# Layer 0 of a four-layer cross-attention kernel: pair-wise loads and a new order of the first transfers

## The chip, the cores and the metric

One Trainium2 chip, eight cores, one program on all of them. Each core has 4 of the 32 batches and its own copy of all weights; the cores exchange nothing. The metric is the device time of the slowest core in microseconds.

## The reference

Four cross-attention blocks run one after the other on `x` (32 x 64 x 256) against the same context `ctx` (32 x 64 x 256). What matters here is layer 0 and the first products of layer 1:

```python
Mn = conv1x1(Wn, bn, inorm(x))
Mm = conv1x1(Wm, bm, inorm(ctx))
A  = softmax(einsum('bct,bcs->bts', Mn, Mm))
Ml = conv1x1(Wl, bl, ctx)
x  = conv1x1(Wo, bo, einsum('bcs,bts->bct', Ml, A)) + x
# layer 1
kh = ctx @ wk + bk
vh = ctx @ wv + bv
```

`inorm` takes mean and variance over the 256 features of a token. In layer 0 the 64 tokens are the channels that are mixed (`Wn` and the like are 64 x 64), and the 256 features are what attends. Layer 1's keys (16 heads of 128) depend on the context alone, not on layer 0.

## The kernel before, in words

A core's 4 batches lie as 2 pairs of 128 tokens (`PAIRS` = 2), a token to a partition: `x_res` and `ctx_tok` are 128 x 2 x 256. `ctx_f` is the context turned, features on the partitions, as the keys and values of layers 1 and 2 want it. `w0` holds the four 64 x 64 matrices of layer 0 on a block diagonal, `cols` all bias columns (88 KB), `w_vo` the product of two of the matrices, made on TensorE at the start.

The big weights of layer 1 and of the MLPs come as a stream of 40 blocks of 512 KB (`STREAM`, issued by SyncE at L277 into a ring of six). Each block is split into a rounded high half (`high`, ScalarE, L607) and the rest (`low`, GpSimd at L320, but VectorE at L749 for block 0), and TensorE makes three products for one. The order of work on each engine is written out by hand in `STEPS`, `SCALAR_STEPS`, `VECTOR_STEPS` and `POOL_STEPS`; an engine runs its list in order and waits on semaphores, so a waiting instruction holds up all that stands behind it.

The start, engine by engine:
- SyncE issues `x_res` whole (L272), `w0` (L273), then the stream and, in between, small rows of values. ScalarE issues `ctx_tok` whole (L658), `ctx_f` (L659), `cols` (L660). These are two DMA queues.
- VectorE waits for `ctx_tok` and takes the statistics of both pairs (L754), waits for `x_res` and does the same, and aggregates all four (L757). GpSimd adds epsilon (L312) and raises to the power -0.5 (L314), once for all four. VectorE then normalizes, pair 0 first (L763). Behind that it copies `w_vo` (L916), waits for `cols` and copies layer 1's bias columns into the keys' place (`k_sb`, L918), adds the bias of the mixes (L921), makes the context's low half (`split`, L777) and block 0's low half (L749), then takes the maxima of the scores (L925).
- ScalarE waits for `ctx_f`, makes the context's high half `ctx_hi` (L665), then block 0's high half (`high(0)`, L607), then waits for `cols` and adds the other bias of the mixes (L730, `l0_mix`).
- TensorE warms up on the identity (L548), multiplies `w0` (L494), does four more warming products, then in this order: `l0_mix` of pair 0 and 1 (L499), `l0_scores` of pair 0 and 1 (L508), the first block of layer 1's keys (L387), the values of layer 0, more keys, and so on. The first keys block needs `ctx_hi`, the low half of the context and both halves of block 0.

Of the kernel before, what the change touches and what calls it, by code (L numbers as in the profile page):

```python
# [8 lines left out]
ALU = mybir.AluOpType  # L9
# [165 lines left out]
def phase_first(nc, A, G):  # L175
    q_scale = float(K1) ** -0.5
    with Mem(nc, "first", G.psum) as m:
# [42 lines left out]

        w0_in, x_in, ctx_in, ctxf_in, cols_in, rows_in = m.sem_list(
            "w0_in x_in ctx_in ctxf_in cols_in rows_in")
        ident_step, v_in, v_apart, v_kept, v_spread_in, x_opened, ctx_high, ctx_split = m.sem_list("ident_step v_in v_apart v_kept v_spread_in x_opened ctx_high ctx_split")
# [45 lines left out]
        with nc.Block() as block:  # L269
            @block.sync  # L270
            def _(sp):
                sp.dma_start(G.x_res[:, :, :], A["x_tok"]).then_inc(x_in, 16)  # L272
                sp.dma_start(w0[:, :, :], A["w0"]).then_inc(w0_in, 16)  # L273
                for n in range(len(STREAM)):
                    if n >= RAW_RING:
# [27 lines left out]
            def _(pool):  # L303
# [6 lines left out]
                pool.wait_ge(half_made, 1)  # L310
                pool.wait_ge(mv_done, 2 * PAIRS)
                pool.tensor_scalar(rstd[:, :], mv[:, :, 1], 1e-5, None, ALU.add).then_inc(eps_added, 1)  # L312
                pool.wait_ge(eps_added, 1)
                pool.tensor_tensor(rstd[:, :], rstd[:, :], G.minus_half[:, 0:2 * PAIRS], ALU.pow).then_inc(rstd_done, 1)  # L314
                def low(n):
# [6 lines left out]
                for step in POOL_STEPS:  # L322
# [16 lines left out]
                    if step[0] == "norm":  # L339
                        n = step[2]  # L340
                        pool.wait_ge(xm_done, PAIRS * (n + 1))
                        if n:
                            pool.wait_ge(xn_done, PAIRS * n)
                        pool.tensor_scalar(x_rstd[:, :], x_mv[:, :, 1], 1e-5, None, ALU.add).then_inc(eps_added, 1)
                        pool.wait_ge(eps_added, n + 2)
                        pool.tensor_tensor(x_rstd[:, :], x_rstd[:, :], G.minus_half[:, 0:PAIRS], ALU.pow).then_inc(xr_done, 1)
                        pool.wait_ge(xr_done, n + 1)
                        pool.wait_ge(x_means_turned, n + 1)
                        pool.tensor_tensor(x_minus_shift[:, :], x_minus_mean[:, :], x_rstd[:, :], ALU.mult).then_inc(x_shifts_made, 1)
# [23 lines left out]
            def _(pe):  # L373
# [138 lines left out]
                def l0_values():  # L512
                    pe.wait_ge(ctx_in, 16)
                    for p in range(PAIRS):
                        for sh in range(2):
                            pe.matmul(y_ps[:, p, sh, :], ctx_tok[:, p, sh * P:sh * P + P], w_vo[:, :], start=True, stop=True)
                    pe.wait_ge(cols_in, 16)
                    pe.matmul(bias_ps, w0[:, 3, :], col(G, "bias0", 2), start=True, stop=True).then_inc(y_psum, 1)
# [80 lines left out]
            def _(act):  # L599
# [57 lines left out]

                act.dma_start(ctx_tok[:, :, :], A["ctx_tok"]).then_inc(ctx_in, 16)  # L658
                act.dma_start(G.ctx_f[:, :, :], A["ctx_f"]).then_inc(ctxf_in, 16)  # L659
                act.dma_start(G.cols[:, :], A["cols"]).then_inc(cols_in, 16)  # L660

# [81 lines left out]
            def _(dve):  # L743
# [6 lines left out]

                for i, (tokens, arrived) in enumerate(((ctx_tok, ctx_in), (G.x_res, x_in))):
                    dve.wait_ge(arrived, 16)
                    for p in range(PAIRS):
                        dve.bn_stats(stats[:, PAIRS * i + p, :], tokens[:, p, :]).then_inc(stats_done, 1)  # L754
                for n in range(2 * PAIRS):
                    dve.wait_ge(stats_done, n + 1)
                    dve.bn_aggr(mv[:, n, :], stats[:, n, :]).then_inc(mv_done, 1)  # L757
                dve.wait_ge(rstd_done, 1)
                dve.wait_ge(mv_done, 2 * PAIRS)
                for p in range(PAIRS):  # L760
                    for i, tokens in ((1, G.x_res), (0, ctx_tok)):
                        n = PAIRS * i + p
                        dve.tensor_scalar(normed0[:, 1 - i, p, :], tokens[:, p, :], mv[:, n, 0:1], rstd[:, n:n + 1],  # L763
                                          ALU.subtract, ALU.mult).then_inc(normed0_done, 1)
                for step in VECTOR_STEPS:
# [148 lines left out]
                    if kind == "l0_weights":  # L914
                        dve.wait_ge(w_vo_psum, 1)
                        dve.tensor_copy(w_vo[:, :], weight_ps).then_inc(w_vo_done, 1)  # L916
                        dve.wait_ge(cols_in, 16)
                        dve.tensor_copy(k_sb[:, :, :, T:KP], col(G, "bias_k", 0, H1).unsqueeze(2).unsqueeze(3).to_broadcast([P, H1, NB, 1]))  # L918
                    if kind == "l0_mix":
                        dve.wait_ge(mix_psum, n + 1)  # L920
                        dve.tensor_scalar(mix[:, n, 1, :], mix_ps[n][1], col(G, "bias0", 1), None, ALU.add).then_inc(mix_dve, 1)  # L921
                    if kind == "l0_scores":
                        dve.wait_ge(s0_psum, n + 1)
# [704 lines left out]
```

## Time and profile before

| | us |
|---|---|
| median of 3 runs | 234.85 (234.16 to 236.66) |
| the profiled execution | 234.6 |
| its longest core span (core 6) | 233.0 |
| its shortest core span (core 5) | 230.6 |
| busy on core 6: TensorE, VectorE, ScalarE, GpSimd | 214.2, 146.5, 127.4, 119.0 |

The profile is of one execution. A span is from a core's first to its last instruction; the time of an execution also has what lies around it (here 1.6 us). TensorE is busy for 92% of the span. The rows that the prediction uses stand in their own section; in a timeline row the columns are start, duration, engine, line, operation and tiles, and in brackets the idle time before it and what ended it. A row with a count (x8) merges instructions that follow one another. `psum` names every PSUM tile, `first_w` is `w0`, `g_keys_place` is `k_sb`, `g_normed` is the normalized input of layer 0.

### The profile page before, as it was taken

To read this page: it belongs to the slowest core of one execution; us is meant where nothing else is said; L and a number is where in the kernel's file an instruction comes from. 1 tells how busy PE (TensorE), PEld (TensorE's weight loads), DVE (VectorE), ACT (ScalarE), POOL (GpSimd) and SP (SyncE) were. 2 spreads that over 40 slices of the span, in tenths; PEclk is the share of its full clock that TensorE was granted. 3 is DMA by queue.
4 is the path that set the end of the run, shared out by engine and by line. 5 is a ranking of instruction groups with operands and counts; after the bars stand their busy time and mean duration, and the time that the engine had idled before them with its cause. 6 is when DMAs were issued, how large, how long until landed. Compare 5 with 4: busy or idle time off the path is not lost. (4 is left out here: it accounts for less than half of the span.)

```text
span 233.0 us, 5249 instructions; the slowest of 8 cores (230.6 to 233.0 us)
## 1 busy us (share of the span) xinstructions
PE 214.2 (92%) x2118; PEld 191.6 (82%) x2118; DVE 146.5 (63%) x299; ACT 127.4 (55%) x235; POOL 119.0 (51%) x86
## 2 busy tenths in 40 slices
PE   7689999998999999999999999799776899789994
PEld 7569887897999999889898999589655777577994
DVE  0589667416666655784668764555279786997371
ACT  2359946266957466646774465659157213652540
POOL 4263999943448367994576765760370068201100
PEclk9999999999999999999999999999999999999999
DMA  5995975279342776899355113200000000000001
GB/s 115 295 321 206 276 257 183 90 217 323 110 167 90 185 178 160 160 267 341 127 183 180 27 68 98 85 0 3 1 0 0 3 3 1 3 4 3 0 3 45
DMA packets 9883, 27.82 MB, mean 119 GB/s; under 512 B 1697, under 2 KB 3074, under 8 KB 9602
## 3 DMA queue, kind: packets, MB, share of 16 engines
q1 hardware_dynamic: 9426, 26.86, 38.6%
q10 hardware_dynamic: 432, 0.61, 1.1%
q8 instruction: 17, 0.28, 0.5%
q14 instruction: 8, 0.07, 0.1%
HBM read 27.19 MB, written 0.28 MB: 118 GB/s over the span
## 5 line engine op out<-in xcount | busy, mean ns | idle before, releaser
L320 POOL TENSOR_TENSOR g_w_lo<-g_w_raw,g_w_hi 128x1024 fp32r<-128x1024 f32 x35 | 84.0, 2420 | 43.6 <-ACT g_w_hi L607 43.6
L607 ACT ACTIVATE g_w_hi<-g_w_raw 128x1024 fp32r<-128x1024 f32 x40 | 41.5, 1064 | 3.3 <-PE psum L400 2.5
L419 PE MATMUL psum<-g_w_hi,first_ot_hi 128*128 128x256 f32 x80 | 23.4, 292 | 0.0
L419 PE MATMUL psum<-g_w_hi,first_ot_lo 128*128 128x256 f32 x80 | 22.6, 282 | 0.0
L419 PE MATMUL psum<-g_w_lo,first_ot_hi 128*128 128x256 f32 x80 | 22.5, 281 | 0.0
L852 DVE SCALAR_TENSOR_TENSOR first_ot_lo<-psum,g_cols,first_ot_hi 128x256 fp32r<-128x256 f32 x32 | 13.3, 476 | 7.7 <-ACT first_ot_hi L708 7.7
L631 ACT ACTIVATE first_q_sb<-psum,g_cols 128x256 f32<-128x256 f32 x32 | 13.2, 474 | 7.9 <-PE psum L387 7.9
L387 PE MATMUL psum<-first_feat_hi,g_w_hi 128*128 128x256 f32 x80 | 16.6, 289 | 0.0
L387 PE MATMUL psum<-first_feat_hi,g_w_lo 128*128 128x256 f32 x80 | 16.0, 281 | 0.0
L387 PE MATMUL psum<-first_feat_lo,g_w_hi 128*128 128x256 f32 x80 | 15.9, 281 | 0.0
L488 PE MATMUL psum<-first_pt,g_values_place 128*128 128x128 f32 x128 | 15.7, 276 | 0.1
L708 ACT ACTIVATE first_ot_hi<-psum,g_cols 128x256 fp32r<-128x256 f32 x32 | 13.0, 486 | 4.4 <-PE psum L488 4.3
L419 PEld LDWEIGHTS psum<-g_w_hi,first_ot_hi 128*128 128x128 f32 x80 | 15.1, 189 | 0.2
L788 DVE TENSOR_SCALAR g_keys_place<-psum,g_cols 128x128 f32<-128x128 f32 x32 | 9.0, 344 | 10.0 <-PE psum L387 10.0
L488 PEld LDWEIGHTS psum<-first_pt,g_values_place 128*128 128x128 f32 x128 | 14.9, 192 | 0.3 <-issue 0.3
L419 PEld LDWEIGHTS psum<-g_w_lo,first_ot_hi 128*128 128x128 f32 x80 | 15.1, 188 | 0.0
L419 PEld LDWEIGHTS psum<-g_w_hi,first_ot_lo 128*128 128x128 f32 x80 | 15.1, 188 | 0.0
L821 DVE TENSOR_TENSOR g_values_place<-psum,first_v_spread 128x512 f32<-128x512 f32 x16 | 11.0, 688 | 6.4 <-PE psum L400 6.1
L387 PE MATMUL psum<-first_ctx_hi,g_w_hi 128*128 128x256 f32 x64 | 13.4, 291 | 1.0 <-DVE g_w_lo L749 0.9
L691 ACT ACTIVATE psum<-psum 128x520 f32<-128x520 f32 x8 | 4.7, 588 | 16.0 <-DVE psum L836 16.0
L400 PE MATMUL psum<-g_w_hi,first_ctx_hi 128*128 128x512 f32 x32 | 13.2, 414 | 0.2 <-DVE g_values_place L821 0.2
L387 PEld LDWEIGHTS psum<-first_feat_hi,g_w_hi 128*128 128x128 f32 x80 | 12.3, 188 | 0.8 <-issue 0.4
(213 smaller groups left out, 544.7 us busy)
## 6 DMA issues: line engine op xcount, KB each, us to landing
g_w_raw<-in_stream SPq DMA_DIRECT2D x40, 512.0 KB, 5.1
first_v_spread<-v_rows SPq DMA_DIRECT2D x2, 1024.0 KB, 6.9
g_wq<-in_wq SPq DMA_DIRECT2D x2, 256.0 KB
g_wo<-in_wo SPq DMA_DIRECT2D x2, 256.0 KB
first_o_rows<-in_o_rows SPq DMA_DIRECT2D x1, 384.0 KB, 5.9
first_ctx_tok<-in_ctx_tok ACTq DMA_DIRECT2D x1, 256.0 KB, 5.9
g_x_res<-in_x_tok SPq DMA_DIRECT2D x1, 256.0 KB, 5.7
g_ctx_f<-in_ctx_f ACTq DMA_DIRECT2D x1, 256.0 KB, 8.0
```

The lines of the kernel that those rows point to most:

```text
L320: pool.tensor_tensor(lo, G.w_raw[:, n % RAW_RING, :], hi.bitcast(F32), ALU.subtract).then_inc(G.low_by_pool, 1)
L387: mm = pe.matmul(fill_ps[f % 2][:, i * TOK:(i + 1) * TOK], w, x, start=(t == 0), stop=(t == 3 * KT - 1))
L400: mm = pe.matmul(fill_ps[f % 2], x, w, start=(k == 0 and t == 0), stop=(k == KT - 1 and t == 2))
L419: mm = pe.matmul(o_ps[:, p, :], x, w, start=(step[2] == 0 and first + f == 0 and p == 0 and t == 0), stop=final)
L488: mm = pe.matmul(c_ps[:, h, :, u, :], v_sb[:, g, u, h * K1:(h + 1) * K1], pt[:, n % 2, h, u, :, :].rearrange("p r t -> p (r t)"), start=Tr ...
L607: act.activation(halves(n)[0], G.w_raw[:, n % RAW_RING, :], ACT.Copy).then_inc(G.w_high, 1)
L631: last = act.activation(q_sb[:, n % 2, h, :], fill_ps[f % 2][:, i * TOK:(i + 1) * TOK], ACT.Identity, bias=col(G, "bq", a * H1 + HG * g + h))
L691: act.activation(s_two, s_two, ACT.Exp, scale=q_scale).then_inc(exp_done, 1)
L708: last = act.activation(ot_hi[:, j % 2, h, :], c_ps[:, h, :, :, :].rearrange("p r u t -> p (r u t)"), ACT.Identity, bias=col(G, "bias_v", ...
L788: last = dve.tensor_scalar(turned_batches(k_sb[:, h, :, 0:T])[:, u], fill_ps[f % 2][:, at:at + P].rearrange("p (r t) -> p r t", t=T), col( ...
L821: dve.tensor_tensor(v_sb[:, n, p, :], fill_ps[f % 2], v_spread[:, n * HG * K1:(n + 1) * HG * K1], ALU.add).then_inc(fill_moved[f % 2], 1)
L852: last = dve.scalar_tensor_tensor(ot_lo[:, j % 2, h, :], c_ps[:, h, :, :, :].rearrange("p r u t -> p (r u t)"), col(G, "bias_v", a * H1 + ...
```

## The change

It splits the transfers of `x_res` and `ctx_tok` by pair, each with its own semaphore. SyncE now issues pair 0 of `x`, `w0`, pair 1 of `x`, then the stream. ScalarE issues pair 0 of the context, `cols`, pair 1 of the context and last `ctx_f`. VectorE takes the statistics pair by pair (context, then x), aggregates after each pair, and normalizes both pairs behind that; GpSimd makes the reciprocal deviations of a pair at a time. TensorE's layer 0 values wait for the context by pair. The copy of the bias columns into `k_sb` (L918) moves from behind `w_vo`'s copy to behind the second mix; the wait for `cols` stands at the mixes.

```diff
--- before.py
+++ after.py
@@ -218,8 +218,8 @@
         prob0_ts = [prob0_t, prob0_t1]
...
-        w0_in, x_in, ctx_in, ctxf_in, cols_in, rows_in = m.sem_list(
-            "w0_in x_in ctx_in ctxf_in cols_in rows_in")
+        w0_in, ctxf_in, cols_in, rows_in = m.sem_list("w0_in ctxf_in cols_in rows_in")
+        x_in, ctx_in = ([m.sem(f"{n}{p}") for p in range(PAIRS)] for n in ("x_in", "ctx_in"))
         ident_step, v_in, v_apart, v_kept, v_spread_in, x_opened, ctx_high, ctx_split = m.sem_list("ident_step v_in v_apart v_kept v_spread_in x_opened ctx_high ctx_split")
...
         x_means_turned, x_shifts_made = m.sem_list("x_means_turned x_shifts_made")
@@ -269,8 +269,9 @@
         with nc.Block() as block:
...
             def _(sp):
-                sp.dma_start(G.x_res[:, :, :], A["x_tok"]).then_inc(x_in, 16)
+                sp.dma_start(G.x_res[:, 0, :], A["x_tok"][:, 0, :]).then_inc(x_in[0], 16)
                 sp.dma_start(w0[:, :, :], A["w0"]).then_inc(w0_in, 16)
+                sp.dma_start(G.x_res[:, 1, :], A["x_tok"][:, 1, :]).then_inc(x_in[1], 16)
                 for n in range(len(STREAM)):
...
                         wait_block(sp, G, n - RAW_RING)
@@ -308,10 +309,11 @@
                 pool.memset(G.minus_half[:, :], -0.5).then_inc(half_made, 1)
...
                 pool.wait_ge(half_made, 1)
-                pool.wait_ge(mv_done, 2 * PAIRS)
-                pool.tensor_scalar(rstd[:, :], mv[:, :, 1], 1e-5, None, ALU.add).then_inc(eps_added, 1)
-                pool.wait_ge(eps_added, 1)
-                pool.tensor_tensor(rstd[:, :], rstd[:, :], G.minus_half[:, 0:2 * PAIRS], ALU.pow).then_inc(rstd_done, 1)
+                for p in range(PAIRS):
+                    pool.wait_ge(mv_done, 2 * p + 2)
+                    pool.tensor_scalar(rstd[:, 2 * p:2 * p + 2], mv[:, 2 * p:2 * p + 2, 1], 1e-5, None, ALU.add).then_inc(eps_added, 1)
+                    pool.wait_ge(eps_added, p + 1)
+                    pool.tensor_tensor(rstd[:, 2 * p:2 * p + 2], rstd[:, 2 * p:2 * p + 2], G.minus_half[:, 0:2], ALU.pow).then_inc(rstd_done, 1)
                 def low(n):
...
                     if n < len(BLOCKS) and not SPLIT_BY_VECTOR[n]:
@@ -342,7 +344,7 @@
                         if n:
...
                         pool.tensor_scalar(x_rstd[:, :], x_mv[:, :, 1], 1e-5, None, ALU.add).then_inc(eps_added, 1)
-                        pool.wait_ge(eps_added, n + 2)
+                        pool.wait_ge(eps_added, PAIRS + n + 1)
                         pool.tensor_tensor(x_rstd[:, :], x_rstd[:, :], G.minus_half[:, 0:PAIRS], ALU.pow).then_inc(xr_done, 1)
...
                         pool.wait_ge(x_means_turned, n + 1)
@@ -510,8 +512,8 @@
                     mm.then_inc(s0_psum, 1)
...
                 def l0_values():
-                    pe.wait_ge(ctx_in, 16)
                     for p in range(PAIRS):
+                        pe.wait_ge(ctx_in[p], 16)
                         for sh in range(2):
...
                     pe.wait_ge(cols_in, 16)
@@ -655,9 +657,10 @@
                         last.then_inc(fill_moved[f % 2], 1)
...
-                act.dma_start(ctx_tok[:, :, :], A["ctx_tok"]).then_inc(ctx_in, 16)
+                act.dma_start(ctx_tok[:, 0, :], A["ctx_tok"][:, 0, :]).then_inc(ctx_in[0], 16)
+                act.dma_start(G.cols[:, :], A["cols"]).then_inc(cols_in, 16)
+                act.dma_start(ctx_tok[:, 1, :], A["ctx_tok"][:, 1, :]).then_inc(ctx_in[1], 16)
                 act.dma_start(G.ctx_f[:, :, :], A["ctx_f"]).then_inc(ctxf_in, 16)
-                act.dma_start(G.cols[:, :], A["cols"]).then_inc(cols_in, 16)
...
@@ -748,18 +751,18 @@
                         dve.wait_ge(G.w_high, n + 1)
...
-                for i, (tokens, arrived) in enumerate(((ctx_tok, ctx_in), (G.x_res, x_in))):
-                    dve.wait_ge(arrived, 16)
-                    for p in range(PAIRS):
-                        dve.bn_stats(stats[:, PAIRS * i + p, :], tokens[:, p, :]).then_inc(stats_done, 1)
-                for n in range(2 * PAIRS):
-                    dve.wait_ge(stats_done, n + 1)
-                    dve.bn_aggr(mv[:, n, :], stats[:, n, :]).then_inc(mv_done, 1)
-                dve.wait_ge(rstd_done, 1)
-                dve.wait_ge(mv_done, 2 * PAIRS)
                 for p in range(PAIRS):
+                    for i, (tokens, arrived) in enumerate(((ctx_tok, ctx_in), (G.x_res, x_in))):
+                        dve.wait_ge(arrived[p], 16)
+                        dve.bn_stats(stats[:, 2 * p + i, :], tokens[:, p, :]).then_inc(stats_done, 1)
+                    for n in (2 * p, 2 * p + 1):
+                        dve.wait_ge(stats_done, n + 1)
+                        dve.bn_aggr(mv[:, n, :], stats[:, n, :]).then_inc(mv_done, 1)
+                for p in range(PAIRS):
+                    dve.wait_ge(rstd_done, p + 1)
+                    dve.wait_ge(mv_done, 2 * p + 2)
                     for i, tokens in ((1, G.x_res), (0, ctx_tok)):
-                        n = PAIRS * i + p
+                        n = 2 * p + i
                         dve.tensor_scalar(normed0[:, 1 - i, p, :], tokens[:, p, :], mv[:, n, 0:1], rstd[:, n:n + 1],
...
                 for step in VECTOR_STEPS:
@@ -914,11 +917,12 @@
                     if kind == "l0_weights":
...
                         dve.tensor_copy(w_vo[:, :], weight_ps).then_inc(w_vo_done, 1)
+                    if kind == "l0_mix":
                         dve.wait_ge(cols_in, 16)
-                        dve.tensor_copy(k_sb[:, :, :, T:KP], col(G, "bias_k", 0, H1).unsqueeze(2).unsqueeze(3).to_broadcast([P, H1, NB, 1]))
-                    if kind == "l0_mix":
                         dve.wait_ge(mix_psum, n + 1)
                         dve.tensor_scalar(mix[:, n, 1, :], mix_ps[n][1], col(G, "bias0", 1), None, ALU.add).then_inc(mix_dve, 1)
+                        if n:
+                            dve.tensor_copy(k_sb[:, :, :, T:KP], col(G, "bias_k", 0, H1).unsqueeze(2).unsqueeze(3).to_broadcast([P, H1, NB, 1]))
                     if kind == "l0_scores":
```

## Rows read from the trace of the kernel before

**Rows 1.** Span and granted clock, three of the eight cores
```profile
core 5: 230.6 us, clock 0.999
...
core 6: 233.0 us, clock 1.000
...
core 7: 231.1 us, clock 1.000
```

**Rows 2.** Timeline, first matmul of the keys on cores 5, 6, 7
```profile
13.83 0.47 PE L387 MATMUL psum<-first_ctx_hi,g_w_hi 128*128 128x256 f32 x2 [0.21 <-DVE g_w_lo L749]
...
15.51 0.48 PE L387 MATMUL psum<-first_ctx_hi,g_w_hi 128*128 128x256 f32 x2 [0.88 <-DVE g_w_lo L749]
...
14.23 0.50 PE L387 MATMUL psum<-first_ctx_hi,g_w_hi 128*128 128x256 f32 x2
```

**Rows 3.** Timeline of core 6, layer 0 up to the first keys block
```profile
7.31 0.73 DVE L754 BATCH_NORM_STATS2 first_stats<-g_x_res 128x6 f32<-128x256 f32 x2
...
8.83 1.05 POOL L314 TENSOR_TENSOR first_rstd<-first_rstd,g_minus_half 128x4 f32<-128x4 f32 x1
...
9.91 0.41 DVE L763 TENSOR_SCALAR g_normed<-g_x_res,first_mv,first_rstd 128x256 f32<-128x256 f32 x1 [1.59 <-POOL first_rstd L314]
...
10.71 1.99 PE L499 MATMUL psum<-g_normed,first_w 128*128 128x256 f32 x8 [0.39 <-DVE g_normed L763]
...
11.41 0.21 DVE L918 COPY g_keys_place<-g_cols 128x64 f32<-128x64 f32 x1
...
12.74 0.48 DVE L921 TENSOR_SCALAR first_mix<-psum,g_cols 128x256 f32<-128x256 f32 x1 [0.38 <-PE psum L499]
...
14.15 1.21 DVE L749 TENSOR_TENSOR g_w_lo<-g_w_raw,g_w_hi 128x1024 fp32r<-128x1024 f32 x1
```

**Rows 4.** Timeline of core 6, ScalarE ahead of layer 0's mixes
```profile
9.23 0.72 ACT L665 ACTIVATE first_ctx_hi<-g_ctx_f 128x256 fp32r<-128x256 f32 x2 [5.81 <-DMA g_ctx_f<-in_ctx_f]
...
10.50 1.06 ACT L607 ACTIVATE g_w_hi<-g_w_raw 128x1024 fp32r<-128x1024 f32 x1 [0.54 <-DMA g_w_raw<-in_stream]
```

**Rows 5.** Timeline of core 7, from block 0's high half to scores
```profile
10.83 1.06 ACT L607 ACTIVATE g_w_hi<-g_w_raw 128x1024 fp32r<-128x1024 f32 x1 [2.67 <-DMA g_w_raw<-in_stream]
...
11.79 0.82 ACT L730 ACTIVATE first_mix<-psum,g_cols 128x256 f32<-128x256 f32 x2
...
12.30 2.00 PE L508 MATMUL psum<-first_mix 64*128 64x256 f32 x16 [1.46 <-ACT first_mix L730]
```

**Rows 6.** DMA issues of core 6: KB each, us to landing
```profile
g_ctx_f<-in_ctx_f ACTq DMA_DIRECT2D x1, 256.0 KB, 8.0
...
first_w<-in_w SPq DMA_DIRECT2D x1, 256.0 KB, 7.7
...
g_cols<-in_cols ACTq DMA_DIRECT2D x1, 88.0 KB, 9.3
```

**Rows 7.** Timeline of core 6, the issues of w0 and of the columns
```profile
1.18 0.42 SPq L273 DMA_DIRECT2D first_w<-in_w  x1
...
1.65 0.45 ACTq L660 DMA_DIRECT2D g_cols<-in_cols  x1
```

**Rows 8.** DMA totals of core 6, 4 to 8 and 8 to 12 us
```profile
DMA packets 357, 0.71 MB, mean 178 GB/s; under 512 B 42, under 2 KB 60, under 8 KB 357
...
DMA packets 556, 1.30 MB, mean 326 GB/s; under 512 B 84, under 2 KB 254, under 8 KB 556
```

**Rows 9.** Timeline of core 6, the power on 128x2
```profile
31.71 0.72 POOL L346 TENSOR_TENSOR first_x_rstd<-first_x_rstd,g_minus_half 128x2 f32<-128x2 f32 x1
```

**Rows 10.** Lines of TensorE, 1 to 5 and 5 to 8 us: busy us, mean ns
```profile
L548 PE MATMUL psum<-g_ident 128*128 128x128 f32 x16 | 3.8, 429 | 1.5 <-POOL g_ident L306 1.5
...
L548 PE MATMUL psum<-g_ident 128*128 128x128 f32 x20 | 2.6, 288 | 0.0
```

**Rows 11.** Timeline of core 6, second keys block and its low half
```profile
14.23 3.38 POOL L320 TENSOR_TENSOR g_w_lo<-g_w_raw,g_w_hi 128x1024 fp32r<-128x1024 f32 x1 [0.77 <-ACT g_w_hi L607]
...
19.45 0.48 PE L387 MATMUL psum<-first_ctx_hi,g_w_hi 128*128 128x256 f32 x2
```

## The prediction

> **What bounds the kernel now.** I read the spans of the cores first, then on each core the time of the first matmul of layer 1's keys, then the timeline back from there. Spans differ by 2.4 us, core 5 being the shortest and core 6 the longest, at one granted clock [rows 1]. The first keys matmul starts at 13.83 us on core 5, 15.51 on core 6, 14.23 on core 7 [rows 2]. Span less start: 216.8, 217.5, 216.9. The other five cores lie between these two ends. So everything from the first keys block on takes about 217.1 us whatever came before, and the time of the kernel is the latest start of the keys plus that. The change touches what lies ahead of the keys, so its worth is the shift of that start on the latest core, as long as nothing behind it moves.
>
> On core 6 the start is set by VectorE. Its last statistics start at 7.31, GpSimd's power ends at 9.88, four normalizations run from 9.91, TensorE's mixes from 10.71, VectorE's second mix starts at 12.74, block 0's low half at 14.15, and the keys wait for that one [rows 2, 3]. ScalarE is done early there: context's high half at 9.23 to 9.95, block 0's high half at 10.50 [rows 4]. On core 7, whose first transfers landed earlier, ScalarE sets it: block 0 landed at 10.83, the high half was made, the first mix followed at 11.79, the scores at 12.30, the keys at 14.23 [rows 2, 5]. So two chains compete, and the change moves both.
>
> **The change, part by part.**
>
> *Pair 0 early.* Both transfers of pair 0 land sooner, but VectorE takes pair 1's statistics before it normalizes pair 0 (the two loops are one behind the other). So nothing of pair 0 passes VectorE before pair 1 of x is there, and pair 1 of x is queued behind `w0`. Pair 0's statistics and its power are hidden in that wait; the early landing itself gains nothing.
>
> *Where pair 1 of x lands.* x and `w0` are the same 512 KB on SyncE's queue as before, and their last byte came at 1.18 + 7.7 = 8.88 [rows 6, 7]. Now x's second half is that last byte. Beside it ScalarE's queue has by then moved 128 + 88 + 128 = 344 KB in place of 512, so 168 KB less are ahead of it. At the two rates that the trace shows around there, 178 and 326 GB/s [rows 8], these are 0.94 and 0.52 us: it lands at 7.9 to 8.4, and I take 8.2. Smaller packets may cost it some of that; the upper bound is no gain at all, 8.9.
>
> *VectorE's chain from there.* Before, 2.60 us passed from the start of the merged pair of statistics (7.31) to the first normalization (9.91); the last single one began half the pair's 0.73 later, at 7.67, so 2.24. The power now works on 128x2, 0.72 in place of 1.05 [rows 3, 9], so 1.91. Pair 1's first normalization starts at 8.2 + 1.9 = 10.1 (pair 0's, which need nothing more, fill that wait). The second ends some 0.74 later (0.33 from start to start, 9.91 to 10.24, and 0.41 for it), at 10.85. Pair 1's mix takes half of 1.99 [rows 3], so VectorE's second mix starts at about 11.9. From there to the keys it was 15.51 - 12.74 = 2.77, and the copy of the bias columns, 0.21 [rows 3], now stands in between: it was cheap where it stood, ahead of the wait for the first mix, and is on the path now. 11.9 + 2.8 + 0.2 gives 14.9 for the keys by this chain; in general it is the landing of x's second half plus 6.7.
>
> *ScalarE's chain.* `ctx_f` goes last on its queue, so it lands where `cols` did, behind the same 600 KB: 1.65 + 9.3 = 10.95 [rows 6, 7], in place of 9.2. From the other side: when x's second half is there (8.2), 512 KB of block 0 and 256 KB of `ctx_f` remain, 768 KB at 326 GB/s [rows 8], 2.4 us, so 10.6. Block 0 alone landed at 10.50 [rows 4], which is the lower end if `ctx_f` gets ahead of it; the upper end, with half of another block in between (256 KB, 0.8 us), is 11.7. I take 10.95. ScalarE must then make `ctx_hi` (0.72, which before lay in the wait for block 0 and cost nothing) and only then `high(0)` and the mixes. From the start of `high(0)` to the keys core 7 shows 14.23 - 10.83 = 3.40 [rows 2, 5]. Sum: 10.95 + 0.72 + 3.40 = 15.07. VectorE's low half of block 0 can begin when `high(0)` ends, 12.73, and is off this path.
>
> *`cols` early.* It takes away a wait at the mixes that some cores had; they now wait for `high(0)` on ScalarE anyway, so it is worth nothing by itself.
>
> *The rest.* One more issue on SyncE (0.42 [rows 7]) puts the stream's issues back, but block 0 stands behind 512 KB in its queue for several us longer than that: nothing, and 0.4 us if the queue were empty. ScalarE's fourth issue precedes a table load, both over long before 9 us. GpSimd's two added small instructions lie in its wait. Behind the start: the second keys block needed a low half that ended at 14.23 + 3.38 = 17.6 and began at 19.45 [rows 11]; 1.8 us of slack hold a shift of some tenths, and the maxima and exponentials follow the scores and low half as before. I count no change in the 217.1.
>
> *Sum.* The later of the two chains, 15.07 against 14.9, is 15.1 on core 6, before 15.51: 0.4 us less. The early cores lose: core 5's keys go from 13.83 to nearly the same 14.8 to 15.1, but 15.1 + 217.5 stays the longest. The profiled execution took 234.6 (span 233.0 and 1.6 around it), so it would be 234.2; the median of the runs shown is 0.25 above the profiled one, so I say 234.4.
>
> **TensorE's clock.** The warming products take a mean of 429 ns from 1 to 5 us and 288 ns from 5 to 8 us, the lower and the higher of its two levels (1.2 and 2.4 GHz), while the granted clock reads 1.00 throughout [rows 1, 10]; it rose after steady work. An idle stretch of 1.46 us ahead of core 7's scores did not bring it down: they took 2.00 us for 16 records [rows 5]. After the change TensorE waits longer there. Core 7's mixes ended at 12.30 - 1.46 = 10.84 before and should end no later now, while its scores start at 10.95 + 0.72 + (12.30 - 10.83) = 13.1: 2.3 us of idling or more, longer than what these rows show as harmless.
> The Trainium skill (TensorE: Matmul & The Clock Gate, Part 1) says that an idle TensorE falls back to half its clock until it has worked again; the trace shows the rise after work, and no row of it a fall. By that rule the scores and first keys would run at the lower level, which is the third rival below; by the rows I count on the higher one.
>
> **The rivals.**
> 1. *The features land late (slower).* If `ctx_f` is held up by the stream, ScalarE's chain moves one for one. It decides from a landing of 15.51 - 4.12 = 11.4 on. At 12.0, the next block wholly in between (1.6 us behind 10.5), the keys start at 16.1, 0.6 us later than now: 235.4. For it: `cols`, with a third of the bytes, landed later than block 0. Against: the bytes ahead are the same.
> 2. *Both land early.* `ctx_f` by 9.8 and x's second half by 7.9: then block 0's landing at 10.50 gates, keys at 10.5 + 3.4 = 13.9 by ScalarE and 14.6 by VectorE, which is 0.9 us less: 233.9, and 233.2 if VectorE's side is earlier still. For it: on its own queue only 344 KB stand ahead of `ctx_f`. Against: `ctx_f`, which ends the first 512 KB of that queue now, was there at 9.23 [rows 4], and 88 KB more came at 10.95.
> 3. *The clock falls in the new gap.* The scores' 2.0 us become 4.0, and the keys behind lose half a us per us until it rises: 2 to 3.5 us on the cores that idle longest, whose keys would start at 17 or later: about 237.
> 4. *The change does not move the start*, since x's second half lands where `w0` did: 8.88 + 6.7 = 15.6: 234.9.
>
> **How the numbers follow.** The forecast of 234.4 has 0.5, its own range being 233.8 to 234.9; no movement (234.9) 0.15, features late 0.17, both early 0.12, the clock 0.06. The range is 233.1 to 236.2: below, both landings at their early ends; above, the late features with a us more, and the clock's case left out. A measurement of this kernel can tell about 1%, 2.3 us, from no change. Faster than that would need the keys at 13.2 on every core, ahead of block 0's 10.50 + 3.40: 0.02. Slower needs the clock's case or features at 13.4: 0.07. Within 1%: 0.91.
>
> **What would show it.** Right: on the latest cores the keys start at 14.8 to 15.3, ScalarE's `ctx_hi` waits for `ctx_f` until about 10.9 and runs right ahead of `high(0)`; the starts of the eight cores lie closer together than the present 1.7 us; VectorE waits for pair 1 of x at about 8.2 before any normalization; spans less starts stay 216.8 to 217.5. Wrong: scores of over 2.0 us (clock), a keys start set by VectorE's low half at 15.5 or more, `ctx_f` at 11.4 or later, or a remainder other than 217.

## The result, and the profile after

The change takes 236.03 us (234.28 to 238.73, 22 runs) against 234.41 us (233.52 to 237.51, 22 runs) before: a ratio of 1.0052, 95% interval 1.0030 to 1.0074. The median is higher by 1.6 us, where 0.4 us faster was forecast. Every ratio here is of fast runs alone, which leaves out those over 1.5% above the kernel's fastest (two of the change, three of e2 below, all with a fallen clock) and the few over 250 us, which are in none of the counts and medians of cores either. The time is inside the stated range and under the 1% that was called measurable, but these runs resolve half a per cent, and the sign was wrong.

The profiled execution took 236.1 us. The spans of the cores, with the granted clock of TensorE over the whole core:

```profile
core 2: 234.5 us, clock 0.985
...
core 4: 234.0 us, clock 0.991
core 5: 231.8 us, clock 1.000
```

The other five cores lie between 232.3 and 233.7 at 1.000. Before, no core of the profile was under 0.999 and the longest was 233.0 [rows 1]. So the two longest cores are the two whose clock fell. The page's row of the granted clock, tenths in 40 slices, has one digit that is not a 9, the third slice (11.7 to 17.6 us):

```profile
PEclk9959999999999999999999999999999999999999
```

The windows of core 2 say when (columns: stretch, TensorE's busy time, weight loads, VectorE, ScalarE, GpSimd, then granted clock, DMA share, GB/s):

```profile
10.00:11.00 1.00, 0.83 (x4) 0.38 (x2) 0.74 (x3) 0.00 (x0) 0.22 (x1) 1.00 1.06 313
11.00:12.00 1.00, 0.96 (x4) 0.77 (x4) 0.58 (x2) 0.38 (x2) 0.00 (x0) 0.81 1.00 319
12.00:13.00 1.00, 0.59 (x2) 0.00 (x0) 0.30 (x1) 1.00 (x3) 0.00 (x0) 0.50 1.03 271
...
17.00:18.00 1.00, 1.00 (x6) 0.59 (x3) 0.58 (x2) 1.00 (x6) 0.68 (x1) 0.50 0.94 340
18.00:19.00 1.00, 1.00 (x8) 1.00 (x8) 0.96 (x4) 0.48 (x3) 0.00 (x0) 0.77 0.92 272
19.00:20.00 1.00, 1.00 (x11) 1.00 (x10) 1.00 (x3) 0.41 (x2) 0.00 (x0) 1.00 0.83 260
```

0.50 of the clock, the lower of its two levels, from 12 to 18 us. What TensorE did before is in its timeline, on core 2:

```profile
6.97 0.39 PE L496 MATMUL psum<-first_w 128*128 128x128 f32 x2
7.19 1.06 PE L550 MATMUL psum<-g_ident 128*128 128x128 f32 x8
9.70 1.13 PE L501 MATMUL psum<-g_normed,first_w 128*128 128x256 f32 x4 [1.45 <-DVE g_normed L766]
11.04 1.54 PE L501 MATMUL psum<-g_normed,first_w 128*128 128x256 f32 x4 [0.21 <-DVE g_normed L766]
13.70 3.78 PE L510 MATMUL psum<-first_mix 64*128 64x256 f32 x16 [1.11 <-ACT first_mix L733]
17.41 0.79 PE L389 MATMUL psum<-first_ctx_hi,g_w_hi 128*128 128x256 f32 x2
```

and, for comparison, on core 5, whose clock stayed up:

```profile
7.16 1.06 PE L550 MATMUL psum<-g_ident 128*128 128x128 f32 x8
9.34 1.13 PE L501 MATMUL psum<-g_normed,first_w 128*128 128x256 f32 x4 [1.12 <-DVE g_normed L766]
10.69 1.13 PE L501 MATMUL psum<-g_normed,first_w 128*128 128x256 f32 x4 [0.22 <-DVE g_normed L766]
12.63 2.00 PE L510 MATMUL psum<-first_mix 64*128 64x256 f32 x16 [0.81 <-ACT first_mix L733]
14.87 0.47 PE L389 MATMUL psum<-first_ctx_hi,g_w_hi 128*128 128x256 f32 x2 [0.23 <-DVE g_w_lo L752]
```

Both run out of work: `w0` and its warming products (L496, L550) are over by 8.3 us, and the mixes (L501), now in two groups of four, wait for VectorE. On core 2 the waits are 1.45, 0.21 and 1.11 us, and the second mix and the scores (L510) run slow: 1.54 for 1.13, and 3.78 for 2.00, as in [rows 5]. The keys then wait for TensorE itself; by ScalarE's chain (12.24 below, plus 3.40) they could have begun at 15.64, so the fall cost 1.8 us. Before, the mixes came as one group of eight, behind 0.39 us of idling on core 6 [rows 3] and at most 1.54 on any core; now as two groups (on core 4, the other that fell, the slow first half runs into the second), behind up to 2.54 us there. The median over the eight cores rose from 0.35 to 1.0 us. The length of this wait alone doesn't decide: core 0 waited 2.00 us and kept its clock, and core 2 lost it behind 1.45, less than the 1.54 that did no harm before.

What VectorE and ScalarE waited for, core 2:

```profile
8.02 0.43 DVE L757 BATCH_NORM_STATS2 first_stats<-first_ctx_tok 128x6 f32<-128x256 f32 x1 [3.06 <-DMA first_ctx_tok<-in_ctx_tok]
8.37 0.41 DVE L757 BATCH_NORM_STATS2 first_stats<-g_x_res 128x6 f32<-128x256 f32 x1
...
10.26 0.41 DVE L766 TENSOR_SCALAR g_normed<-g_x_res,first_mv,first_rstd 128x256 f32<-128x256 f32 x1 [0.61 <-POOL first_rstd L316]
```

and ScalarE on the same core:

```profile
11.62 0.72 ACT L668 ACTIVATE first_ctx_hi<-g_ctx_f 128x256 fp32r<-128x256 f32 x2 [7.71 <-DMA g_ctx_f<-in_ctx_f]
12.24 1.04 ACT L609 ACTIVATE g_w_hi<-g_w_raw 128x1024 fp32r<-128x1024 f32 x1
```

VectorE idles 3.06 us for the second half of the *context*; x's second half, which the forecast watched, is picked up right behind it. Over the eight cores x's is taken at 8.0 to 9.5 us. The first halves' statistics ran at about 4 us and were used by nothing until then. `ctx_hi` waits for `ctx_f` until 10.6 to 11.7 us.

The first keys matmul starts at 14.87 us (core 5) to 17.41 us (core 2), and span less start is 216.9 to 217.6 on all eight cores, as before.

One profile doesn't say how often the clock falls. The granted clock that each run lists for each core does: under 0.997 on 43 of 176 core runs of the change (24%), and on 27 of 904 (3.0%) of the kernel before, over its runs beside the experiments. The median span of the change's cores is 232.3 us with no fall, 234.0 at about 0.993 and 235.5 at about 0.985. The slowest of eight decides: at 24% a core, 1 - 0.76^8 = 89% of runs should have a fall (19 of 22 had one); at 3.0%, 22% (26 of 113 had).

### The profile page after: what moved, and what is told of

Its sections match the earlier page's. It is cut to its first block and busy times, and to the rows that moved or that the text cites. A ratio compares the mean times of both kernels' runs of the same rounds, so it can differ in the third digit from the quotient of the medians.

```text
span 234.5 us, 5256 instructions; the slowest of 8 cores (231.8 to 234.5 us)
## 1 busy us (share of the span) xinstructions
PE 216.2 (92%) x2118; PEld 192.9 (82%) x2118; DVE 146.5 (62%) x299; ACT 127.3 (54%) x235; POOL 118.9 (51%) x88
## 5 line engine op out<-in xcount | busy, mean ns | idle before, releaser
L421 PEld LDWEIGHTS psum<-g_w_hi,first_ot_hi 128*128 128x128 f32 x80 | 15.1, 188 | 0.3
L421 PEld LDWEIGHTS psum<-g_w_lo,first_ot_hi 128*128 128x128 f32 x80 | 15.1, 189 | 0.0
L421 PEld LDWEIGHTS psum<-g_w_hi,first_ot_lo 128*128 128x128 f32 x80 | 15.1, 188 | 0.0
L389 PE MATMUL psum<-first_ctx_hi,g_w_lo 128*128 128x256 f32 x64 | 13.0, 284 | 0.0
```

What stands on the lines that cost most here:

```text
L389: mm = pe.matmul(fill_ps[f % 2][:, i * TOK:(i + 1) * TOK], w, x, start=(t == 0), stop=(t == 3 * KT - 1))
L421: mm = pe.matmul(o_ps[:, p, :], x, w, start=(step[2] == 0 and first + f == 0 and p == 0 and t == 0), stop=final)
```

## The experiments

For each kernel: the ratio to the kernel before in the same job with its 95% interval, core runs with a fallen clock, and the median span of cores without a fall (before: 231.6 us, 3.0%).

| kernel | ratio | falls | core without fall |
|---|---|---|---|
| the change | 1.0052 (1.0030 to 1.0074) | 43 of 176 | 232.3 |
| e1_fill | 1.0048 (1.0014 to 1.0082) | 4 of 88 | 232.7 |
| e2_compute_only | 0.9978 (0.9942 to 1.0015) | 7 of 96 | 231.4 |
| e3_transfers_only | 1.0143 (1.0118 to 1.0169) | 28 of 40 | 233.2 |
| e4_before_no_gap | 1.0031 (1.0005 to 1.0058) | 10 of 88 | 231.5 |
| e5_fill_wait | 1.0011 (0.9982 to 1.0040) | 1 of 96 | 232.5 |
| e6_compute_wait | 0.9955 (0.9933 to 0.9978) | 1 of 88 | 231.2 |
| e7_before_wait | 0.9984 (0.9955 to 1.0013) | 2 of 88 | 231.7 |
| e8_change_wait | 1.0040 (1.0013 to 1.0066) | 22 of 96 | 232.4 |
| e9_halves_first | 1.0000 (0.9970 to 1.0030) | 1 of 96 | 232.7 |
| e10_halves_first_cols_last | 1.0007 (0.9975 to 1.0038) | 0 of 96 | 232.9 |
| e11_compute_wait_fill | 0.9957 (0.9929 to 0.9986) | 0 of 88 | 231.2 |
| e12_mixes_first | 0.9990 (0.9953 to 1.0026) | 3 of 96 | 232.0 |
| e13_x_halves | 1.0002 (0.9968 to 1.0036) | 7 of 88 | 232.0 |
| e14_ctx_order | 1.0107 (1.0068 to 1.0146) | 42 of 56 | 233.6 |

**Is it the idling, and which half of the change brings it?** e1 keeps TensorE at work in the gaps of the change:

```diff
-WARMING, WARMING_GAP = 17, 4
+WARMING, WARMING_GAP = 17, 9
                     if kind == "l0_mix":
                         l0_mix(n)
+                        if n:
+                            keep_busy(2)
```

> The changed kernel with more warming products on TensorE and nothing else: nine in place of four behind w0's product, two behind the second mix. Theory C (the clock: TensorE idles ahead of the mixes and of the scores, on some cores its clock falls to half for 2 to 7 us, and the slowest core is one of these): no core has a granted clock under 0.998 in a fast run, the time is that of the changed kernel's runs without a fall, 234.3 to 234.8, ratio to before 0.998 to 1.003. Theory L (the late landings of x's second half and of the context's features alone make the kernel slower): the time stays at 235.5 to 236.2, ratio 1.004 to 1.007, whatever the clock reads.

e2 takes the change's order of the computation with the transfers of before:

```diff
-                sp.dma_start(G.x_res[:, 0, :], A["x_tok"][:, 0, :]).then_inc(x_in[0], 16)
+                sp.dma_start(G.x_res[:, :, :], A["x_tok"]).then_inc(x_in[0], 16)
                 sp.dma_start(w0[:, :, :], A["w0"]).then_inc(w0_in, 16)
-                sp.dma_start(G.x_res[:, 1, :], A["x_tok"][:, 1, :]).then_inc(x_in[1], 16)
...
-                act.dma_start(ctx_tok[:, 0, :], A["ctx_tok"][:, 0, :]).then_inc(ctx_in[0], 16)
-                act.dma_start(G.cols[:, :], A["cols"]).then_inc(cols_in, 16)
-                act.dma_start(ctx_tok[:, 1, :], A["ctx_tok"][:, 1, :]).then_inc(ctx_in[1], 16)
+                act.dma_start(ctx_tok[:, :, :], A["ctx_tok"]).then_inc(ctx_in[0], 16)
                 act.dma_start(G.ctx_f[:, :, :], A["ctx_f"]).then_inc(ctxf_in, 16)
+                act.dma_start(G.cols[:, :], A["cols"]).then_inc(cols_in, 16)
```

> Only the compute order of the change: pair by pair on VectorE and GpSimd and the bias copy at its new place, but the transfers of before (x and context whole, features second, columns last). Both theories put the loss into the transfers, so both expect no loss: ratio 0.996 to 1.001, keys on the late cores 0.2 to 0.5 us earlier (the power of pair 0 lies beside pair 1's statistics, the bias copy gives back 0.2). Clock below 0.998 on no more cores than the kernel before has. If the compute order is what costs, 1.004 or more.

e3 is the converse, these transfers in the kernel before, whose statistics and values wait by pair and are otherwise as they were:

```diff
-                sp.dma_start(G.x_res[:, :, :], A["x_tok"]).then_inc(x_in, 16)
+                sp.dma_start(G.x_res[:, 0, :], A["x_tok"][:, 0, :]).then_inc(x_in[0], 16)
                 sp.dma_start(w0[:, :, :], A["w0"]).then_inc(w0_in, 16)
+                sp.dma_start(G.x_res[:, 1, :], A["x_tok"][:, 1, :]).then_inc(x_in[1], 16)
...
-                    dve.wait_ge(arrived, 16)
                     for p in range(PAIRS):
+                        dve.wait_ge(arrived[p], 16)
```

> Only the transfers of the change, with the compute order of before (all four statistics, one power for all, then the normalizations). Both theories: as slow as the change or slower, 1.004 to 1.010, since the four statistics and the larger power come behind the late half of x. Theory C: cores with a clock of 0.985 to 0.993 in most runs, and runs without such a core at 234.3 to 235.3. Theory L: the runs without such a core are as slow as the rest.

e4 takes the four warming products behind `w0` out of the kernel before:

```diff
-WARMING, WARMING_GAP = 17, 4
+WARMING, WARMING_GAP = 17, 0
```

> The kernel before with the four warming products behind w0's product taken out; no other work is added or moved, and nothing waits for these products. Theory C: TensorE idles a us longer ahead of the mixes, the clock falls on some cores in most runs (0.985 to 0.993), and the time rises by 0.8 to 2 us, ratio 1.003 to 1.009, with no change in any landing. Theory L: no change, 0.998 to 1.002.

Filling the gaps took the falls from 24% to 4 of 88; emptying the gap of before brought them from 3.0% to 11% (10 of 88), its three runs without a fall staying at 234.25 us. With no transfer moved in e4, more idling ahead of the mixes is shown to bring more falls. It isn't all: in e4's profile TensorE idles there as long as in the change (a median of 1.0 us in both), yet half as many core runs fall. The change's mixes also stand in two groups; what that adds was not tested alone. The two halves part: the order of the computation alone is no slower (0.9978; its seven runs without a fall have a median of 233.49 us, 21 such runs of before 234.24), the transfers alone lose 1.4%, more than the whole change. But e1 did not win back its time: 1.0048. Seven of its runs had no fall, with a median of 234.81 us, and four had one, at 237.3. The one of these that was profiled fell for another reason, on core 1, where VectorE and GpSimd each take a low half (VectorE's row, GpSimd's, then TensorE's first keys):

```profile
14.05 3.36 DVE L754 TENSOR_TENSOR g_w_lo<-g_w_raw,g_w_hi 128x1024 fp32r<-128x1024 f32 x1
```

```profile
13.98 2.35 POOL L322 TENSOR_TENSOR g_w_lo<-g_w_raw,g_w_hi 128x1024 fp32r<-128x1024 f32 x1 [0.61 <-ACT g_w_hi L611]
```

```profile
17.56 0.47 PE L389 MATMUL psum<-first_ctx_hi,g_w_hi 128*128 128x256 f32 x2 [2.83 <-DVE g_w_lo L754]
```

GpSimd began 0.07 us ahead, VectorE's subtraction took 3.36 in place of 1.21 us, TensorE idled 2.83 us ahead of the keys, and its clock read 0.50 to 0.51 from 18 to 21 us. Most of this core's loss is the subtraction's 2.15 us themselves: its span less start is 218.2 us, at most 1.3 more than without a fall.

**Is that collision the cause in the change?** One line keeps GpSimd's low half of block 1 behind VectorE's of block 0. It was put into e1 (e5), e2 (e6), the kernel before (e7) and the change alone (e8):

```diff
                         pool.wait_ge(G.w_high, n + 1)
+                        if n == 1:
+                            pool.wait_ge(G.low_by_vector, 1)
```

> The changed kernel with the added warming products and one wait more: GpSimd's low half of block 1 waits for VectorE's low half of block 0. Theory K (the falls of the clock that were left with the warming products come from VectorE's low half taking 3.36 us beside GpSimd's, after which TensorE idles): no core below 0.997 in any run, the time at that of the runs without a fall, 234.6 to 235.0, ratio 1.001 to 1.004, the rest being the late landings. Theory C alone (only the idle ahead of the mixes and scores counts): one core in twenty still falls and the ratio stays at 1.005.

> The transfers of before, the compute order of the change, and the wait of GpSimd's low half of block 1 for VectorE's of block 0. Theory K: the falls that the compute order alone showed (7 of 96 core runs) go, the time is 233.3 to 233.8, ratio 0.995 to 0.998. Theory C: they stay, 233.9 and 0.998.

> The kernel before with only the wait of GpSimd's low half of block 1 for VectorE's of block 0. Theory K: its few falls (7 of 224 core runs) go, runs of over 235.5 vanish, the median moves little: ratio 0.996 to 1.000. Theory C: the falls stay, 0.999 to 1.001. If the wait costs GpSimd time that TensorE needs, over 1.001.

> The changed kernel with only that wait, no warming products. Theory C: TensorE's idle stretches ahead of the mixes stay, so do most of the falls: over 12% of the core runs below 0.997, ratio 1.003 to 1.007. Theory K alone: no core below 0.997, the time of the change without a fall, 234.3 to 234.8, ratio 0.999 to 1.002.

Not the cause: with the wait alone the change still falls on 22 of 96 core runs and loses 0.4%. With the filling too (e5), falls are all but gone (1 of 96) and the ratio is not distinguishable from 1. Only the filling differs between e8 and e5, timed in the same job: their means are 235.6 and 235.1 us (95% interval of the difference 0.1 to 0.9), over half of the 0.9 us that e8 loses against 234.8. The late landings are what is left: e5's eleven runs without a fall have a median of 234.97 us, 28 such runs of before 234.44. On the kernel before the wait is not distinguishable from nothing. With the computation of the change and the transfers of before, e6, it gives 233.71 us, ratio 0.9955 (0.9933 to 0.9978): faster than both kernels. Its latest cores start the keys at about 15 us, core 1 for one:

```profile
7.89 0.49 PE L497 MATMUL psum<-first_w 128*128 128x128 f32 x2 [0.96 <-DMA first_w<-in_w]
8.21 1.06 PE L551 MATMUL psum<-g_ident 128*128 128x128 f32 x8
9.70 2.15 PE L502 MATMUL psum<-g_normed,first_w 128*128 128x256 f32 x8 [0.43 <-DVE g_normed L766]
11.79 2.00 PE L511 MATMUL psum<-first_mix 64*128 64x256 f32 x16
14.90 0.47 PE L390 MATMUL psum<-first_ctx_hi,g_w_hi 128*128 128x256 f32 x2 [1.11 <-DVE g_w_lo L752]
```

The mixes are one group again, 0.43 us behind the warming products. The first statistics start when the context lands; on core 1 of e6 and core 6 of before these are:

```profile
6.70 0.43 DVE L757 BATCH_NORM_STATS2 first_stats<-first_ctx_tok 128x6 f32<-128x256 f32 x1 [6.70 <-DMA first_ctx_tok<-in_ctx_tok]
```

```profile
6.64 0.75 DVE L754 BATCH_NORM_STATS2 first_stats<-first_ctx_tok 128x6 f32<-128x256 f32 x2 [6.64 <-DMA first_ctx_tok<-in_ctx_tok]
```

From there to the keys it is 8.2 us on this core of e6 (8.8 on core 7, where `w0` landed late) and was 8.9 before (to 15.51 [rows 2]). Those 0.7 us are what the new order of the computation wins there; e2's runs without a fall win as much without the wait.

**Which transfer makes the cores without a fall later (232.5 against 231.2)?** e9 puts the halves first in e5, e10 also moves the bias columns behind the features:

```diff
                 sp.dma_start(G.x_res[:, 0, :], A["x_tok"][:, 0, :]).then_inc(x_in[0], 16)
-                sp.dma_start(w0[:, :, :], A["w0"]).then_inc(w0_in, 16)
                 sp.dma_start(G.x_res[:, 1, :], A["x_tok"][:, 1, :]).then_inc(x_in[1], 16)
+                sp.dma_start(w0[:, :, :], A["w0"]).then_inc(w0_in, 16)
...
-                act.dma_start(G.cols[:, :], A["cols"]).then_inc(cols_in, 16)
                 act.dma_start(ctx_tok[:, 1, :], A["ctx_tok"][:, 1, :]).then_inc(ctx_in[1], 16)
+                act.dma_start(G.cols[:, :], A["cols"]).then_inc(cols_in, 16)
```

> The changed kernel with warming products and the wait, so that the clock is out of the way, and both halves of x ahead of w0, both halves of the context ahead of the columns; the features stay last. Theory L in two parts: x's second half lands as whole x did, so VectorE's chain leaves; the features still land at 11 or later, so ScalarE's chain sets the keys at 14.7 to 15.7. Ratio 0.998 to 1.002, spans of cores without a fall 232.0 to 232.5. If the place of x's second half is all of the remaining loss: 0.995 to 0.998, spans of 231.3.

> As the one before, and the features ahead of the columns, which is the order of the kernel before with its two large transfers cut in halves. Theory L: both landings are back, the keys start at 13.2 to 14.7 as with the transfers of before, ratio 0.994 to 0.998. If cutting a transfer in halves costs by itself (twice the packets, one more issue on each queue), the keys start later than that and the ratio is 0.999 or more.

In e9 x's second half was there at 4.8 to 5.9 us and nothing was won: the features were still last, `high(0)` started at 11.5 to 13.0, and the keys followed by 3.4 us on most cores. In e10 `high(0)` was back at 10.3 to 11.4, but `w0` came last on its queue, and the nine warming products that stand behind it held the mixes up. That filler was mine, so e10's time settles nothing on halves. Its landings say more: they have the order of e6 but for the cut in halves, and the features were there at 7.4 to 10.0 us (median 8.6) where e6 has 6.9 to 9.4 (7.9).

e11 adds two warming products behind the second mix of e6 (the second half of e1's edit); e12 brings the columns forward in e6 and lets ScalarE mix ahead of `high(0)`:

```diff
-                act.dma_start(G.ctx_f[:, :, :], A["ctx_f"]).then_inc(ctxf_in, 16)
                 act.dma_start(G.cols[:, :], A["cols"]).then_inc(cols_in, 16)
+                act.dma_start(G.ctx_f[:, :, :], A["ctx_f"]).then_inc(ctxf_in, 16)
...
-SCALAR_STEPS = [("l0_mix", 0, 0), ("l0_mix", 0, 1), ("high", 0, 1)
+SCALAR_STEPS = [("l0_mix", 0, 0), ("l0_mix", 0, 1), ("high", 0, 0), ("high", 0, 1)
...
-                high(0)
```

> The transfers of before, the compute order of the change, the wait on GpSimd, and two warming products behind the second mix. With the wait alone one core run in 88 fell. Theory C: none falls, the rest is equal: 233.3 to 233.8, ratio 0.994 to 0.997. If the products get in the way of the scores, 0.998 or more.

> The transfers of before with the columns ahead of the features, the compute order of the change and the wait, and on ScalarE the two mixes ahead of block 0's high half. The columns land at about 6, so the mixes need not wait for block 0 (10.5) and its high half; scores 0.5 to 1 us earlier on the cores whose x is early, keys at 13.0 to 14.4 there. Ratio 0.991 to 0.996 if the scores on ScalarE's chain set the keys; no better than 0.9955 if the low half of block 0 sets them; worse if the late cores' mixes hold up the high half.

e11 is e6 again (0.9957): nothing was left to fill. e12, timed in the same job, is 0.7 us behind it: `high(0)` moved to 11.4 to 12.8 us, behind the mixes, and these behind `ctx_hi`, as the features came late. The earliest core of e12, and the latest of e6:

```profile
9.99 0.72 ACT L668 ACTIVATE first_ctx_hi<-g_ctx_f 128x256 fp32r<-128x256 f32 x2 [6.57 <-DMA g_ctx_f<-in_ctx_f]
```

```profile
9.41 0.72 ACT L668 ACTIVATE first_ctx_hi<-g_ctx_f 128x256 fp32r<-128x256 f32 x2 [5.99 <-DMA g_ctx_f<-in_ctx_f]
```

With no transfer cut, the columns ahead of the features put these back from 6.9 to 9.4 us to 10.0 to 11.2 (medians 7.9 and 10.8); in the change it is 10.6 to 11.7.

Last, one queue of the change at a time, in e6: e13 with SyncE's three transfers of the change, e14 with ScalarE's four (both edits are among the lines above).

> The change's order of the computation with GpSimd's wait, and of the change's transfers only those of SyncE: x in halves around w0; ScalarE's queue as before. If SyncE's order is what lets the clock fall (w0 lands ahead of x's second half, so the warming products behind it end long before the mixes): TensorE idles 1.5 us or more ahead of the mixes, falls on over 10% of the core runs, ratio 1.002 or more, and the version with the transfers of before (0.9955) is not reached. If ScalarE's order is what costs: falls on at most 3% of the core runs, 0.994 to 0.998.

> The change's order of the computation with GpSimd's wait, and of the change's transfers only those of ScalarE: context in halves around the bias columns, features last; SyncE's queue as before. If the features' late landing is the cost: high(0) starts at 11.2 or later on most cores, keys 3.4 us behind it, clean cores 0.5 to 1 us longer than with the transfers of before (231.2), ratio 0.998 to 1.003, few falls (at most 5% of the core runs), since w0 still lands last on its queue. If ScalarE's order is harmless: 0.994 to 0.997.

SyncE's order takes back e6's gain, between the two expectations: falls on 8% of the core runs, cores at 232.0 us. ScalarE's order is the heavy one: 42 of 56 core runs with a fall and 233.6 us without one, worse than with both queues changed, and far from the few falls that were expected of it. Core 3 of e14, VectorE and TensorE:

```profile
10.00 0.43 DVE L758 BATCH_NORM_STATS2 first_stats<-first_ctx_tok 128x6 f32<-128x256 f32 x1 [4.17 <-DMA first_ctx_tok<-in_ctx_tok]
```

```profile
7.68 1.06 PE L551 MATMUL psum<-g_ident 128*128 128x128 f32 x8
11.67 1.14 PE L502 MATMUL psum<-g_normed,first_w 128*128 128x256 f32 x4 [2.93 <-DVE g_normed L767]
13.01 2.07 PE L502 MATMUL psum<-g_normed,first_w 128*128 128x256 f32 x4 [0.21 <-DVE g_normed L767]
15.45 3.79 PE L511 MATMUL psum<-first_mix 64*128 64x256 f32 x16 [0.36 <-ACT first_mix L734]
19.17 0.64 PE L390 MATMUL psum<-first_ctx_hi,g_w_hi 128*128 128x256 f32 x2
```

The context's second half is taken only at 9.4 to 10.3 us over the cores (7.7 to 9.2 in the change), and TensorE idles for 2.93 us here. The DMA issues of core 2, KB each and us to landing, of e14:

```profile
g_x_res<-in_x_tok SPq DMA_DIRECT2D x1, 256.0 KB, 3.6
...
g_ctx_f<-in_ctx_f ACTq DMA_DIRECT2D x1, 256.0 KB, 10.1
g_cols<-in_cols ACTq DMA_DIRECT2D x1, 88.0 KB, 5.4
```

and of e13:

```profile
first_ctx_tok<-in_ctx_tok ACTq DMA_DIRECT2D x1, 256.0 KB, 3.6
g_x_res<-in_x_tok SPq DMA_DIRECT2D x2, 128.0 KB, 5.0
g_ctx_f<-in_ctx_f ACTq DMA_DIRECT2D x1, 256.0 KB, 6.2
```

In each, the queue that kept its 256 KB transfer whole (2 KB to a partition, where a half has 1 KB) lands it at 3.6 us on this core (3.2 to 4.8 over the cores), and the other queue falls behind. With both whole, these two transfers take 3.4 to 6.0 us (the kernel before and e6). It would fit two queues that take turns by piece and not by byte; no run varied the piece of one queue alone, so it stays a reading.

## Why the prediction was wrong, step by step

- *Everything behind the first keys matmul is a constant of about 217.1 us* held: 216.9 to 217.6 after.
- *Pair 0's early landing gains nothing* held. *x's second half lands at 8.2*, at most 8.9, missed what gates it: VectorE took it at 8.0 to 9.5, on four cores later than the bound, because the context's own second half, behind the columns on ScalarE's queue, came at 7.7 to 9.2 and is taken first. When x's half itself landed these rows don't show.
- *Landing plus 6.7* was well sized: on core 0, 9.50 to 16.09 is 6.59. So was *`high(0)` plus 3.40*: on core 1, 12.19 to 15.58 is 3.39.
- *`ctx_f` at 10.95, between 10.6 and 11.7*: 10.6 to 11.7. The value was that of the third core to have it where the latest one counts; three cores are past the 11.4 of rival 1, and with `ctx_hi` behind it `high(0)` starts at 11.2 to 12.3. Both chains thus came out later than 15.1 on the late cores, and in place of 0.4 us won, cores without a fall lost 0.7 (231.6 to 232.3).
- *"By the rows I count on the higher one"* is the step that failed. The clock's fall was rival 3, with its mechanism, at a chance of 0.06 and about 237 us; runs with a fall have a median of 236.1. The three runs without one took 234.28, 234.56 and 234.78. That the forecast's 234.4 lies among them is luck: it stood for a gain on the 234.85 of three runs, and these are no gain on the 234.24 of 21 runs of before without a fall. Of the 1.6 us, then, some 0.3 to 0.5 are the late landings (234.56 against 234.24, in only three runs, and e5's 234.97 against 234.44); most of the rest goes with the clock, and e4 and e5 show the idling behind it. Two things were missed. The gap that mattered was not only the one ahead of the scores that I priced: the warming products stand behind `w0`, whose product starts earlier now on five of the eight profiled cores, and pair 1's normalization starts later on seven; so TensorE idles ahead of the mixes for up to 2.54 us and works on them in two short groups. And one idle stretch of 1.46 us that did no harm on one core [rows 5] says little of a thing that happens at random to eight, of which the slowest counts.
- The Trainium skill (TensorE: Matmul & The Clock Gate, Part 1) says that a TensorE that stands idle drops to half its clock. The rows agree now: 0.50 on core 2 from 12 to 18 us. I set it aside for want of a row that showed a fall.
- *`cols` early is worth nothing by itself* looked at the wait alone. Their 88 KB now stand ahead of the context's second half and of the features, in the order that costs most (e14, 1.0107). e12 shows their part: whole transfers with the columns ahead put the features back by 2.9 us (medians), nearly to where the change has them. The context's second half, taken at 7.7 to 9.2 us behind them, was taken at 4.5 to 5.6 in e9, ahead of them.

What stays open: whether halving costs where one queue alone is cut (both cut, e10, moved the features by some 0.7 us, in one profile each); why 88 KB ahead of the features cost them 2.9 us; and what decides, at like idling, on which core the clock falls. In e14's profile the three cores that waited 1.76 to 2.17 us for the mixes kept their clock and the five that waited 2.46 to 2.94 lost it; but in the change one lost it at 1.45, and in e4 one kept it at 2.40.

## What to carry to other kernels

Where products on dummy data keep TensorE's clock up, they are tied to what triggers them: a transfer that lands earlier moves them away from the gap that they bridged, so place them again, against the work that they wait for. Price an event that strikes one core in four by the slowest of eight, which has it in nine runs of ten. And of a change in several parts, time the parts alone: here the order of the computation, with the old transfers and one wait on GpSimd, gains 0.45%, and the transfers lose more than that.

## What was unexpected of the hardware

Two subtractions of 128x1024 on VectorE and GpSimd don't share, they queue: GpSimd first by 0.07 us and VectorE takes 3.36 us in place of 1.21; VectorE first, and GpSimd takes 3.38 [rows 11] in place of 2.4 (2.39 in e6, behind VectorE's). The Trainium skill (SBUF — State Buffer, Who interferes with whom) says that a VectorE instruction with two inputs in SBUF and a GpSimd instruction that reads SBUF exclude each other, and that the order of issue decides who waits; the two rows of e1 agree. A lead of 0.07 us cost VectorE 2.15 us on that core.

A transfer of 88 KB issued ahead of one of 256 KB on the same queue put it back by 2.9 us (e12 against e6), where 88 KB alone are some 0.3 to 0.5 us at the rates of [rows 8], an estimate.
